# One decoder layer with top-2-of-8 experts on one core: the last 256 tokens go through all eight experts unsorted, the other fifteen blocks are sorted in four chunks

## The chip, the cores and the metric

The kernel runs on one core of one Trainium2 chip. The metric is device time in microseconds (us) of that core. Five engines run their own instruction streams and meet at semaphores: TensorE (PE in the profile, its weight loads PEld), VectorE (DVE), ScalarE (ACT), GpSimd (POOL) and SyncE (SP, which here only issues DMAs).

## What is computed

4096 tokens (64 sequences of 64) of width 128 go through causal self-attention with 16 heads, cross-attention on a context of the same shape, and a mixture of experts, each followed by a residual and a layernorm. The mixture, cut from the reference:

```python
router_weights = jax.nn.softmax(xf @ rw + rb, axis=-1)
topw, topi = jax.lax.top_k(router_weights, K)          # K = 2 of E = 8
topw = jax.nn.softmax(topw, axis=-1)
combine = jnp.zeros((T, E)).at[jnp.arange(T)[:, None], topi].add(topw)
h = jax.nn.gelu(jnp.einsum('td,edf->etf', xf, w1) + b1[:, None, :], approximate=False)
eo = jnp.einsum('etf,efd->etd', h, w2) + b2[:, None, :]
out = jnp.einsum('etd,te->td', eo, combine)
```

The reference runs every token through every expert and weighs six of the eight results with zero. D is 128, the hidden width FF is 512.

## The kernel before, in words

**Blocks, units, slots.** The tokens are 16 blocks of 256. A block is two units of 128 tokens, each once for self- and once for cross-attention. Time is laid out by hand in numbered slots (from -5 to END): every engine's program is a loop over slots, and `slot(g)` of each engine says which steps of which unit it does there. Four slots belong to one block: `unit_at(g)` gives a self-attention unit in the first two and a cross-attention unit, two blocks behind, in the last two. A unit's scores stand in slot g, its exponentials in g+1, its weighting of V in g+2, its output projection and residual in g+3, its normalization in g+4, its transposed rows and router logits in g+5. Up to slot 63 every slot has a unit of scores; after that only slots 66, 67, 70 and 71. `ATTENTION_END` is slot 77.

**Sorted experts.** The blocks are in chunks, `CHUNK = (3, 4, 5, 4)`. When a chunk's last cross-attention is through, it is routed: `route_logits`, `route_probs`, `route_positions`, `route_weights` on VectorE (slots `ROUTE[c]` to `ROUTE[c]`+2, with two exponentials on ScalarE and `ranks` on TensorE) find the two experts of each token and the row at which it stands when tokens are sorted by expert. GpSimd scatters the tokens to those rows of `xs` in DRAM (`scatter`, L716, one indirect DMA for 128 tokens and one of the two picks; three in a slot, or eight from slot 77 on). The sorted rows are worked off in tiles of 128 rows that belong to one expert each. A chunk has `(2 * nt * P + E * (P - 1)) // P` tiles, enough for the worst rounding: 19, 23, 27 and 23, 92 in all. For a tile SP loads the expert's weights (L558, 512 KB, four buffers) and the sorted rows (L567, for two tiles), TensorE turns the rows (L1430), multiplies up in f16 with high and low parts (`up`, L1448 and L1452), ScalarE does the gelu (L862), TensorE multiplies down in f32 (`down`, L1463 and L1466), ScalarE copies (L870), SP stores the result to `ys` (L574). `tile_slots()` spreads a chunk's tiles over the slots up to the next chunk's start; the last chunk's run at four a slot (slots 83 to 88).

**Groups.** A group is a block's last step: GpSimd gathers the two results of each token (`fetch_picks`, L730, four indirect DMAs; it waits until the chunk's last rows are stored, and until the sum of the group two before is done), VectorE adds and takes the statistics (`gather_sum`, two slots later), GpSimd does the reciprocal root (`last_spread`, L736 and L738, three slots later), VectorE normalizes (`final_norm`, four later), GpSimd applies gain and offset and stores (`last_gain`, L744, L747, L750, five later). `group_slots()` sets their slots: 53, 55, 57, then 74, 76, 78, 80, then 85, 87, 89, 91, 93 for chunk 2, and 94 to 97 for chunk 3.

Every engine works through its slots strictly in order. The lines that `group_in` puts in a slot stand, on GpSimd, in the order

```python
if u := unit_at(g - 4):
    gain(u)
for c, n, k in scatters_at(g):
    scatter(c, n, k)
if (f := group_in(g)) is not None:
    fetch_picks(f)
if (f := group_in(g - 3)) is not None:
    last_spread(f)
...
if (f := group_in(g - 5)) is not None:
    last_gain(f)
```

## Time and profile before

| | us |
|---|---|
| median of 3 runs | 808.45 (807.45 to 810.43) |
| the profiled execution's own time | 811.67 |
| its span, first to last instruction | 809.9 |
| PE busy / PEld busy | 571.3 / 449.0 |
| DVE / ACT / POOL busy | 481.6 / 443.9 / 399.4 |
| mean granted TensorE clock | 0.865 |

The span is what the rows below are placed in; the device time of the same execution is 1.8 us longer. "Busy" of PE is the sum of pipelined matmuls and no measure of its peak. In the rows, `w_hl` and `w_in` also stand for buffers that were laid into the room of those tensors: the hidden activations, the gathered rows, the sums and the weight buffers of the tiles. `bank` is PSUM.

### The profile page before, as it was taken

The page shows a single profiled execution, that of the slowest core. Times are in us where ns is not written, and L with a number is a line of the kernel's source. Part 1 is how long each engine was busy: PE and PEld are TensorE (multiplying, and loading weights), DVE is VectorE, ACT ScalarE, POOL GpSimd, SP SyncE. Part 2 cuts the span into 40 slices and gives each one's busy share as a digit, 9 for nine tenths or more (in the row PEclk, how much of TensorE's full clock was granted, in tenths as well). Part 3 has the DMA queues.
Part 4 walks back from the last instruction along what each step waited for, and adds up shares of the span by engine and source line. Part 5 has one row for each costly group of instructions (what it writes and reads, how often), then busy time and mean ns, then how long its engine had stood idle before and what let it go on. Part 6 is the DMA issues. An engine that isn't in the chain of part 4 may idle for free. (4 is left out here: it accounts for less than half of the span.)

```text
span 809.9 us, 20908 instructions
## 1 busy us (share of the span) xinstructions
PE 571.3 (71%) x7708; PEld 449.0 (55%) x7708; DVE 481.6 (59%) x1279; ACT 443.9 (55%) x820; POOL 399.4 (49%) x611
## 2 busy tenths in 40 slices
PE   2676667677677689878998888877778877778100
PEld 1344445445444476756766766656667766777100
DVE  4455887866786777887875788894431152240231
ACT  1324543534333489986997988876674553334000
POOL 7222243323347444435852567548723447671574
PEclk9967986976858999997999998999889999899655
DMA  4352565833133555553755556445546777897110
GB/s 111 103 172 67 147 201 147 275 91 87 37 91 99 173 157 165 144 157 114 216 153 175 163 165 175 139 121 167 154 134 184 240 232 238 275 291 243 43 39 26
DMA packets 140676, 123.85 MB, mean 153 GB/s; under 512 B 12352, under 2 KB 122960, under 8 KB 140576
## 3 DMA queue, kind: packets, MB, share of 16 engines
q1 hardware_dynamic: 135520, 111.75, 46.1%
q0 software_dynamic: 5056, 10.76, 4.6%
q8 instruction: 63, 1.03, 0.5%
q14 instruction: 37, 0.30, 0.1%
HBM read 85.24 MB, written 39.32 MB: 154 GB/s over the span
## 5 line engine op out<-in xcount | busy, mean ns | idle before, releaser
L992 DVE TENSOR_REDUCE row_max<-bank 128x16 bf16<-128x1024 f32 x64 | 78.3, 1223 | 72.0 <-PE bank L1339 71.3
L707 POOL TENSOR_TENSOR prob_lo<-probT,prob_hi 128x384 f16<-128x384 f32 x64 | 70.0, 1093 | 93.2 <-ACT prob_hi L821 92.9
L1387 PE MATMUL bank<-consts,o_n 128*128 128x64 f32 x256 | 47.7, 317 | 85.0 <-DVE o_n L1011 77.6
L1466 PE MATMUL bank<-w_in,w_hl 128*128 128x128 f32 x736 | 106.4, 290 | 0.0
L1387 PEld LDWEIGHTS bank<-consts,o_n 128*128 128x128 f32 x256 | 39.5, 221 | 99.6 <-issue 78.0
L1466 PEld LDWEIGHTS bank<-w_in,w_hl 128*128 128x128 f32 x736 | 93.6, 199 | 0.3
L818 ACT ACTIVATE probT<-bank 128x1024 f32<-128x1024 f32 x64 | 65.6, 1025 | 48.9 <-PE bank L1363 48.4
L730 POOL DMA_INDIRECT w_hl<-ys,pos x64 | 63.3, 989 | 43.7 <-DMA ys<-w_hl 23.5
L693 POOL TENSOR_TENSOR veps<-mv,eps 128x1 f32<-128x1 f32 x64 | 14.4, 224 | 142.4 <-DVE mv L1030 142.3
L862 ACT ACTIVATE w_hl<-bank 128x512 f32<-128x512 f32 x92 | 55.0, 598 | 50.2 <-PE bank L1452 49.3
L1452 PE MATMUL bank<-xT,w_in 128*128 128x128 f16 x1104 | 81.5, 227 | 0.0
L716 POOL DMA_INDIRECT xs<-x_hl,pos x64 | 66.6, 1040 | 29.2 <-issue 18.7
L985 DVE TENSOR_TENSOR prob_lo<-probT,prob_hi 128x640 f16<-128x640 f32 x64 | 63.5, 993 | 22.4 <-ACT prob_hi L821 22.4
L1452 PEld LDWEIGHTS bank<-xT,w_in 128*128 128x128 f16 x1104 | 70.2, 102 | 0.0
L1165 DVE TENSOR_SCALAR w_hl<-w_hl,fmv,frs 128x128 f32<-128x128 f32 x32 | 17.2, 580 | 87.0 <-POOL frs L738 76.5
L1363 PEld LDWEIGHTS bank<-q_st,k_all 128*64 128x64 f16 x2048 | 45.5, 128 | 36.7 <-issue 36.7
L821 ACT ACTIVATE prob_hi<-bank 128x1024 f16<-128x1024 f32 x64 | 65.1, 1018 | 0.0
L830 ACT ACTIVATE oT<-bank 128x128 f32<-128x128 f32 x64 | 17.7, 277 | 77.4 <-PE bank L1400 62.9
L681 POOL TENSOR_TENSOR yg<-yn,ln_g 128x128 f32<-128x128 f32 x64 | 29.6, 462 | 59.9 <-DVE yn L1039 59.8
L1351 PE MATMUL bank<-max_diag,consts_bf 128*128 128x512 bf16 x128 | 47.9, 461 | 10.3 <-DVE max_diag L997 10.3
L997 DVE TENSOR_TENSOR max_diag<-consts_bf,row_max 128x1024 bf16<-128x1024 bf16 x64 | 51.9, 811 | 2.2
L1363 PE MATMUL bank<-q_st,k_all 128*64 128x64 f16 x2048 | 53.1, 214 | 0.0
(149 smaller groups left out, 1532.6 us busy)
## 6 DMA issues: line engine op xcount, KB each, us to landing
w_in<-w_scr SPq DMA_DIRECT2D x92, 512.0 KB, 3.8
q_scr<-q_hl SPq DMA_DIRECT2D x64, 128.0 KB
k_scr<-k_hl SPq DMA_DIRECT2D x64, 128.0 KB
q_st<-q_scr SPq DMA_DIRECT2D x32, 256.0 KB, 3.8
k_all<-k_scr SPq DMA_DIRECT2D x128, 64.0 KB, 2.8
xs_tile<-xs SPq DMA_DIRECT2D x44, 128.0 KB, 3.8
ys<-w_hl SPq DMA_DIRECT2D x44, 128.0 KB
xs<-xs_tile SPq DMA_DIRECT2D x2, 1472.0 KB, 6.8
```

The lines of the kernel that those rows point to most:

```text
L707: pool.tensor_tensor(p_lo[u.buf][:, h, :], probT[u.buf][:, h, :], p_hi[u.buf][:, h, :], ALU.subtract).then_inc(lo_second[u.kind], 1)
L716: pool.indirect_dma_start(xs[c], bass.IndirectOffsetOnAxis(pos[c][:, k, t:t + 1], 0), x2_hl[:, n, :], None).then_inc(scattered[c], 16)
L730: pool.indirect_dma_start(got[f % 2][:, t, k, :], None, ys[c], bass.IndirectOffsetOnAxis(pos[c][:, k, n:n + 1], 0)).then_inc(got_in[f % 2] ...
L818: act.activation(probT[u.buf][:, :, :].rearrange("p h q -> p (h q)"), bank[:, KEYS:KEYS + 2, :].rearrange("p a n -> p (a n)"), ACT.Exp, sc ...
L821: act.activation(p_hi[u.buf][:, :, :].rearrange("p h q -> p (h q)"), bank[:, KEYS:KEYS + 2, :].rearrange("p a n -> p (a n)"), ACT.Exp, sca ...
L862: act.activation(hid[x.par][:, :, :].rearrange("p c t -> p (c t)"), expert_h(x), ACT.Gelu, scale=1 / W1_SCALE).then_inc(h_done, 1)
L985: dve.tensor_tensor(p_lo[u.buf][:, h, :], probT[u.buf][:, h, :], p_hi[u.buf][:, h, :], ALU.subtract).then_inc(lo_first[u.kind], 1)
L992: dve.reduce_max(row_max[u.buf][:, :], bank[:, SC:SC + 2, :].rearrange("p a (h k) -> p (a h) k", k=S), AX.X).then_inc(max_done[a], 1)
L1363: last = pe.matmul(bank[64 * h:64 * h + 64, KEYS + n, 64 * hh:64 * hh + 64], k[:, gg, j, c:c + 64], q[:, gg, c:c + 64], start=False, stop= ...
L1387: last = pe.matmul(turned_o[:, 64 * b:64 * b + 64], o_n[u.buf][:, b, :, :, :].rearrange("p c a d -> p (c a d)"), consts[:, C_DELTA:C_TRI], ...
L1452: last = pe.matmul(v[:, c * P:(c + 1) * P], w1_t[x.wb][:, i, c * P:(c + 1) * P], xT[x.par][:, j * P:(j + 1) * P], start=False, stop=True, ...
L1466: last = pe.matmul(expert_y(x), hid[x.par][:, c, :], w2_t[x.wb][:, c, :], start=False, stop=c == FC - 1, skip_group_check=True)
```

## The change

`CHUNK` becomes `(3, 4, 4, 4, 1)`. The first four chunks (fifteen blocks) are sorted as before, with 19, 23, 23 and 23 tiles, 88 in all. The last block is its own chunk `DENSE`; it is routed (logits, probabilities, the two picks, their weights) but not ranked, scattered, tiled or gathered. Instead `comb` gets each token's weight for every expert, zero where the expert was not picked, and for each expert `last_up` multiplies all 256 tokens by its up weights, `last_gelu` is one gelu over 1024 columns, `last_down` multiplies down, and `add_expert` on VectorE adds the result, times the weight of that expert, to `last_sum`. The eight experts stand in slots 90 to 93, two a slot.

```diff
-CHUNK = (3, 4, 5, 4)
+CHUNK = (3, 4, 4, 4, 1)
 CHUNKS = len(CHUNK)
+DENSE = CHUNKS - 1
...
+DENSE0, DENSE_RATE = TILE_SLOT[-1] + 2, 2
...
 def group_slots():
 
     out = []
-    for c in range(CHUNKS):
-        step = 2 if MOE0[c] < ATTENTION_END - 4 else 1
-        g0 = max([TILE_SLOT[FIRST_TILE[c] + TILES_OF[c] - 1] + 1 + step] + [out[-1] + step for _ in out[-1:]])
-        out += [g0 + step * i for i in range(CHUNK[c])]
-    return out
+    for c in range(DENSE):
+        g = TILE_SLOT[FIRST_TILE[c] + TILES_OF[c] - 1] + 2
+        for i in range(CHUNK[c]):
+            g = max([g] + [out[-1] + (2 if out[-1] < ATTENTION_END else 1) for _ in out[-1:]])
+            out.append(g)
+    return out + [max(out[-1] + 1, DENSE0 + E // DENSE_RATE - 2)]
...
+            def load_dense_weights(x):
+
+                sp.wait_ge(y_ready, x.m - WB + 1)
+                sp.dma_start(w_t[x.wb][:, :], w_scr[x.e * P:(x.e + 1) * P, :]).then_inc(wt_in[x.wb], 16)
...
+            def last_gelu(x):
+                act.wait_ge(dh_ready, x.e + 1)
+                if x.e >= 2:
+                    act.wait_ge(y_ready, x.m - 1)
+                act.activation(last_hid[x.par].rearrange("p c t -> p (c t)"), last_h(x).rearrange("p a n -> p (a n)"), ACT.Gelu,
+                               scale=1 / W1_SCALE).then_inc(dh_done, 1)
...
+            def add_expert(x):
+
+                dve.wait_ge(y_ready, x.m + 1)
...
+                for t in range(PAIRS):
+                    last = dve.scalar_tensor_tensor(last_sum[:, t, :], last_y(x)[:, t * P:(t + 1) * P], comb[:, t, x.e:x.e + 1],
+                                                    x_rows[:, TILES - PAIRS + t, :] if x.first else last_sum[:, t, :], ALU.mult, ALU.add)
+                last.then_inc(dy_added, 1)
...
                 if (f := group_in(g - 4)) is not None:
                     final_norm(f)
+                for x in dense_in(g):
+                    add_expert(x)
                 if (f := group_in(g - 2)) is not None:
-                    gather_sum(f)
+                    if f == NBLK - 1:
+                        dve.wait_ge(dy_added, E)
+                        sum_stats(f, last_sum)
+                    else:
+                        gather_sum(f)
...
+            def last_up(x):
...
+                v = last_h(x).rearrange("p a n -> p (a n)")
+                for c in range(FC):
+                    pe.matmul(v[:, c * BT:(c + 1) * BT], b_all[:, c * P:(c + 1) * P], sel_all[:, 0, x.e:x.e + 1].to_broadcast([P, BT]),
+                              start=c % 2 == 0, stop=True, skip_group_check=True)
+                for c in range(FC):
+                    for i, j in ((0, 0), (0, 1), (1, 0)):
+                        last = pe.matmul(v[:, c * BT:(c + 1) * BT], w1_t[x.wb][:, i, c * P:(c + 1) * P], lastT[:, j, :],
+                                         start=False, stop=True, skip_group_check=True)
+                last.then_inc(dh_ready, 1)
+
+            def last_down(x):
+
+                pe.wait_ge(dh_done, x.e + 1)
+                if x.first:
+                    pe.wait_ge(tx_done, NMOE)
+                elif x.e >= 2:
+                    pe.wait_ge(dy_added, x.e - 1)
+                v = last_y(x)
+                for t in range(PAIRS):
+                    pe.matmul(v[:, t * P:(t + 1) * P], sel_all[:, 1, x.e:x.e + 1].to_broadcast([P, P]), b_all[:, FF:FF + D],
+                              start=t == 0, stop=False, skip_group_check=True)
+                for t in range(PAIRS):
+                    for c in range(FC):
+                        last = pe.matmul(v[:, t * P:(t + 1) * P], last_hid[x.par][:, c, t * P:(t + 1) * P], w2_t[x.wb][:, c, :], start=False,
+                                         stop=c == FC - 1, skip_group_check=True)
+                last.then_inc(y_ready, 1)
```

What the new table of slots does to the order, worked out from its functions. Tiles up to slot 71: 42 before, 50 now. Tiles in slots 72 to 82: 27 before, 15 now. Tiles of chunk 3 in slots 83 to 88: 23 and 23. Chunk 2 is routed in slots 56 to 58 (before 60 to 62), chunk 3 in slots 72 to 74 (before 76 to 78), the last block in slots 76 to 78. The scatters of chunk 3 stand in slots 75 to 80, three a slot (before eight in slot 79 and eight in slot 80). Chunk 2's groups (blocks 7 to 10) stand in slots 84 to 87, chunk 3's (11 to 14) in slots 90 to 93, the last block's in slot 94.

On GpSimd, from the gather of block 6 (before: with all the scatters of chunk 3 behind it; `w_hl<-ys,pos` is a gather, `xs<-x_hl,pos` a scatter, `frs` and `final_var_eps` the spread of a group). Before:

```order
L730 DMA w_hl<-ys,pos 128x128 x4
L716 DMA xs<-x_hl,pos 2944x256 x8
L736 TENSOR_TENSOR final_var_eps<-fmv,eps 128x2
L738 TENSOR_TENSOR frs<-final_var_eps,minus_half 128x2
L744 TENSOR_TENSOR w_hl<-w_hl,ln_g 128x256
L747 TENSOR_TENSOR w_hl<-w_hl,ln_b 128x256
L750 DMA out<-w_hl 128x2x128
L716 DMA xs<-x_hl,pos 2944x256 x8
```

Now, behind the gather of block 6 (slot 74) and the spread of the last unit:

```order
L734 TENSOR_TENSOR yg<-yn,ln_g 128x128
L740 TENSOR_TENSOR x_rows<-yg,ln_b 128x128
L769 DMA xs<-x_hl,pos 2944x256 x3
L789 TENSOR_TENSOR final_var_eps<-fmv,eps 128x2
L791 TENSOR_TENSOR frs<-final_var_eps,minus_half 128x2
L797 TENSOR_TENSOR w_hl<-w_hl,ln_g 128x256
L800 TENSOR_TENSOR w_hl<-w_hl,ln_b 128x256
L803 DMA out<-w_hl 128x2x128
L769 DMA xs<-x_hl,pos 2944x256 x3
L754 TENSOR_TENSOR x_hl<-x_rows,x_hl 128x128
L769 DMA xs<-x_hl,pos 2944x256 x3
```

The rest of chunk 3's scatters (six and one) follow with a spread, a low part and two more gains and stores between them: three gains, two spreads and two low parts in all, where one spread and one gain stood between the scatters before.

On VectorE, in slots 91 to 93 (`tok_in` is `last_sum`, `lg` is `comb`; L1262 to L1247 are `gather_sum`):

```order
L1233 SCALAR_TENSOR_TENSOR tok_in<-bank,lg,tok_in 128x128
L1233 SCALAR_TENSOR_TENSOR tok_in<-bank,lg,tok_in 128x128
L1262 SCALAR_TENSOR_TENSOR w_hl<-w_hl,cw,x_rows 128x128
L1262 SCALAR_TENSOR_TENSOR w_hl<-w_hl,cw,x_rows 128x128
L1262 SCALAR_TENSOR_TENSOR w_hl<-w_hl,cw 128x128
L1262 SCALAR_TENSOR_TENSOR w_hl<-w_hl,cw 128x128
L1242 BN_STATS fst<-w_hl 128x6
L1242 BN_STATS fst<-w_hl 128x6
L1245 COPY carrier<-consts 128x1
L1247 BN_AGGR fmv<-fst 128x2 x2
L1233 SCALAR_TENSOR_TENSOR tok_in<-bank,lg,tok_in 128x128
L1233 SCALAR_TENSOR_TENSOR tok_in<-bank,lg,tok_in 128x128
```

The first two rows are the addition of expert 5, the last two that of expert 6: the sum of block 11 stands between them, and the sum of block 12 behind the addition of expert 7.

## Rows read from the trace of the kernel before

**Rows 1.** Windows: busy of each engine (instructions), granted clock, DMA share, GB/s.

```profile
486.20:604.20 118.00, 92.64 (x1344) 76.28 (x1340) 79.30 (x229) 88.79 (x149) 71.49 (x105) 0.91 0.51 152
656.20:689.20 33.00, 24.22 (x285) 22.80 (x282) 9.23 (x34) 13.31 (x35) 25.84 (x30) 0.95 0.77 238
689.20:751.80 62.60, 50.32 (x601) 47.86 (x601) 13.51 (x51) 26.05 (x67) 32.31 (x40) 0.95 0.82 259
751.80:809.90 58.10, 0.00 (x0) 0.00 (x0) 16.88 (x57) 0.00 (x0) 36.28 (x49) 0.53 0.13 37
```

**Rows 2.** Timeline of the end: start us, us, engine, line, operation, [idle <-releaser].

```profile
751.48 0.28 ACT L870 ACTIVATE w_hl<-bank 128x128 f32<-128x128 f32 x1 [0.72 <-PE bank L1466]
754.14 0.94 POOL L730 DMA_INDIRECT w_hl<-ys,pos  x1 [21.46 <-DMA ys<-w_hl]
...
763.40 1.02 POOL L730 DMA_INDIRECT w_hl<-ys,pos  x1 [0.94 <-DVE w_hl L1146]
...
800.47 0.75 POOL L750 DMA_DIRECT2D out<-w_hl  x1 [0.30 <-POOL w_hl L747]
```

**Rows 3.** Timeline of ScalarE: first gelu of slots 38, 42, 45, 51, 52, 62.

```profile
326.73 0.60 ACT L862 ACTIVATE w_hl<-bank 128x512 f32<-128x512 f32 x1
...
356.81 0.60 ACT L862 ACTIVATE w_hl<-bank 128x512 f32<-128x512 f32 x1
...
389.10 0.60 ACT L862 ACTIVATE w_hl<-bank 128x512 f32<-128x512 f32 x1
...
438.23 0.60 ACT L862 ACTIVATE w_hl<-bank 128x512 f32<-128x512 f32 x1
...
448.54 0.60 ACT L862 ACTIVATE w_hl<-bank 128x512 f32<-128x512 f32 x1
...
534.26 0.60 ACT L862 ACTIVATE w_hl<-bank 128x512 f32<-128x512 f32 x1
```

**Rows 4.** The same for slots 64, 72, 73, 77 and 83.

```profile
551.73 0.60 ACT L862 ACTIVATE w_hl<-bank 128x512 f32<-128x512 f32 x1
...
604.21 0.60 ACT L862 ACTIVATE w_hl<-bank 128x512 f32<-128x512 f32 x1
...
613.99 0.60 ACT L862 ACTIVATE w_hl<-bank 128x512 f32<-128x512 f32 x1 [0.53 <-PE bank L1452]
...
645.05 0.60 ACT L862 ACTIVATE w_hl<-bank 128x512 f32<-128x512 f32 x1 [0.53 <-PE bank L1452]
...
689.23 0.60 ACT L862 ACTIVATE w_hl<-bank 128x512 f32<-128x512 f32 x1 [2.50 <-PE bank L1452]
```

**Rows 5.** Timeline: chunk 3 from its positions to its first rows.

```profile
655.29 0.16 DVE L1115 CAST pos<-cw 128x8 uint32<-128x8 f32 x1
...
656.23 1.01 POOL L716 DMA_INDIRECT xs<-x_hl,pos  x1 [10.48 <-DVE pos L1115]
...
679.10 0.97 POOL L716 DMA_INDIRECT xs<-x_hl,pos  x1 [0.30 <-issue]
...
682.70 0.38 SPq L567 DMA_DIRECT2D xs_tile<-xs  x1
```

**Rows 6.** Groups of instructions, 600 to 810 us: count, busy us, mean ns, idle before.

```profile
L730 POOL DMA_INDIRECT w_hl<-ys,pos x52 | 50.5, 971 | 40.0 <-DMA ys<-w_hl 23.5 <-issue 14.2 <-DVE w_hl L1146 2.4
L750 POOL DMA_DIRECT2D out<-w_hl x13 | 10.4, 798 | 4.1 <-POOL w_hl L747 4.1
L744 POOL TENSOR_TENSOR w_hl<-w_hl,ln_g 128x256 f32<-128x256 f32 x13 | 9.4, 723 | 0.1
L738 POOL TENSOR_TENSOR frs<-final_var_eps,minus_half 128x2 f32<-128x2 f32 x13 | 9.3, 715 | 1.0
```

**Rows 7.** Timeline of TensorE: 12 up matmuls, 4 down matmuls (8 records), two of 512 columns.

```profile
748.61 0.83 PE L1452 MATMUL bank<-xT,w_in 128*128 128x128 f16 x12
...
749.33 1.11 PE L1466 MATMUL bank<-w_in,w_hl 128*128 128x128 f32 x8
...
305.19 0.61 PE L1351 MATMUL bank<-max_diag,consts_bf 128*128 128x512 bf16 x2
```

More of the change, by code:

```diff
@@ L152 @@
 OPEN = [SCATTER[c] + -(-2 * NT[c] // scatters_in(SCATTER[c])) for c in range(CHUNKS)]
[L153 removed]
+MOE0 = [o + 2 for o in OPEN[:DENSE]]
 TAIL_RATE = 4
@@ L175, in __init__ @@
         self.m = m
-        self.c = next(c for c in reversed(range(CHUNKS)) if m >= FIRST_TILE[c])
+        self.c = next(c for c in reversed(range(DENSE)) if m >= FIRST_TILE[c])
         self.k = m - FIRST_TILE[self.c]
@@ L211, in asked_at_open @@
 def asked_at_open(slot):
-    for c in range(CHUNKS):
+    for c in range(DENSE):
         if OPEN[c] == slot:
@@ L261, in cleared_at @@
 def cleared_at(slot):
-    return next((c for c in range(CHUNKS) if CLEAR_SLOT + CLEAR_EVERY * c == slot), None)
+    return next((c for c in range(DENSE) if CLEAR_SLOT + CLEAR_EVERY * c == slot), None)
 def scatters_at(slot):
-    for c in range(CHUNKS):
+    for c in range(DENSE):
         n = scatters_in(SCATTER[c])
@@ L761, in slot @@
                     scatter(c, n, k)
-                if (f := group_in(g)) is not None:
+                if (f := group_in(g)) is not None and Unit(CROSS, Block(f), 0).chunk() < DENSE:
                     fetch_picks(f)
@@ L870, in copy_y, with last_turned @@
                 act.activation(y_t[x.yb][:, x.half, :], expert_y(x), ACT.Copy).then_inc(y_done, 1)
+            def last_turned():
+                act.wait_ge(yT_done[CROSS], TILES)
+                act.wait_ge(q_out[SELF], 32 * NBLK)
+                for p in range(PAIRS):
+                    last = act.activation(lastT[:, 0, p * P:(p + 1) * P], x2_tile[p][:, :], ACT.Copy)
+                last.then_inc(lastT_hi, 1)
+            def last_gelu(x):
[4 more added lines that the diff above has]
+                               scale=1 / W1_SCALE).then_inc(dh_done, 1)
             def tile_step(x):
@@ L939, in slot @@
                     copy_turned(Tile(FIRST_TILE[c]))
+                if g == ATTENTION_END:
+                    last_turned()
+                for x in dense_in(g):
+                    last_gelu(x)
             for g in range(FIRST, END + 1):
@@ L1282, in found_at @@
                 def found_at(q, k):
-                    if (c := routed_at(q, 2)) is not None:
+                    if (c := routed_at(q, 2)) is not None and c < DENSE:
                         return route, ROUTE_STEPS * c + RANKS_READ
@@ L1549, in slot @@
                     turn_tile(Tile(FIRST_TILE[c]))
+                for x in dense_in(g):
+                    if x.first:
+                        last_up(x)
+                    if y := x.near(1):
+                        last_up(y)
+                    last_down(x)
             for g in range(FIRST, END + 1):
```

133 lines of the change are left out of this document (102 added, 31 removed).

## The prediction

> **What bounds the kernel now.** I read the windows first, then the timeline of the end, then the first gelu of each slot as a clock of the hand-made slots, then the chain that leads to chunk 3. The windows [rows 1] show four regimes. While attention runs (486 to 604 us) no engine is full: TensorE, ScalarE and VectorE are at two thirds to four fifths, and each slot is a chain through all of them. From 656 to 752 us only tiles run; DMA is at 0.77 to 0.82 and TensorE's weight loads at 0.69 to 0.77, so a tile costs transfers and TensorE at once. From 751.8 us on TensorE does nothing for 58 us; GpSimd works 36 us of it. The end [rows 2] is GpSimd's order: the last tile's copy ends at 751.76, the gathers of chunk 3 can start only at 754.14 because the last rows of `ys` must have landed, the second group's gather waits for VectorE, and the last store is issued at 800.47, ending at 801.22. From there to the end of the span it is 8.7 us, which the change leaves alone. So the time of before is: T, the end of the last sorted tile (751.8), plus 49.5, plus 8.7. I work out what T and the 49.5 become.
>
> **T, step by step.** The change removes four sorted tiles (92 to 88), moves eight into slots 52 to 71, and moves chunk 3's routing and scatters forward.
>
> (a) Eight more tiles under attention. A slot with one tile took 7.52 us in the mean (326.73 to 356.81, four slots [rows 3]); slot 51, with two, took 10.31, so a second tile costs 2.8 there. It cannot cost less than TensorE's own 0.83 + 1.11 = 1.9 us [rows 7]. I take 2.4, between the two since slot 51 also opened a chunk: 8 x 2.4 = +19.2 (ends 15.5 and 22.3).
>
> (b) Chunk 2's routing moves from slots 60 to 62 into full slots. Chunk 1's, in full slots, made slots 42 to 44 take 32.3 where three plain ones take 22.6: 9.7 more [rows 3]. Chunk 2's left slots 62 and 63 at 17.5 for 15.0: 2.4 more [rows 3, 4]. The difference of 7.3 is the upper end, nothing the lower; chunk 1's slots carried other work too (the first scatters), so I take +4. The extra 27 operations of the last block's routing on VectorE and its two exponentials fall in slots 76 to 78, where VectorE is at 0.28 [rows 1]; they cost nothing in the sum. If that cover were gone it would be some 5 us.
>
> So slot 72's first gelu moves from 604.2 [rows 4] to 627.4.
>
> (c) From there to chunk 3's positions. Slot 72 took 9.78 us with three tiles [rows 4]; with one, 9.8 - 2 x 2.8 = 4.2. Before, slot 77's first gelu (645.05 [rows 4]) stood 10.4 us ahead of the positions (655.29 plus 0.16 [rows 5]); now slot 73 holds two tiles, and the last unit's residual and statistics stand ahead of the positions on VectorE. I take 12.8 (ends 10.4 and 16). Positions at 627.4 + 4.2 + 12.8 = 644.4, 11.0 earlier than before.
>
> (d) GpSimd's scatters. Before, the first was issued 0.8 us behind the positions, and the sixteen ended at 680.07, 23.8 us after the first began, with one spread and one gain between them [rows 5]. Now they wait behind the last unit's gain, for which VectorE must first finish the routing, a normalization, a sum and the unit's own normalization: I take 6 us for the 0.8 (ends 0.8 and 8). Between them stand two more gains with their store, one more spread, two low parts: a gain is 2 x 0.72 + 0.80 + 0.4 of issue = 2.6, a spread 0.95 [rows 6], a low part 0.5 by estimate; 5.2 + 0.95 + 1.0 = 7.2, so 31.0 (ends 29 and 35). Last scatter issued by 644.4 + 6 + 31.0 = 681.4; the rows were asked for 2.6 us behind that before (682.70 [rows 5]), so at 684.0 now: 1.3 us **later**, though the positions are 11 us earlier. Three scatters a slot on an engine with gathers and gains in its way is the price.
>
> (e) The 23 tiles of chunk 3. From 682.70 to T it was 69.1 us. SP had waited on the scatters with weights queued behind the wait; now TensorE comes to this point early and the first tiles' weights are there. I take off two tiles' transfers, 5 us: 64 (ends 60 and 69). T = 684.0 + 64 = 748.0, 3.8 earlier. Four tiles fewer at 3 us each would be 12; eight of them go to the steps above.
>
> What TensorE's clock does here: its granted clock was 0.53 in the window in which it was idle and 0.95 where tiles ran [rows 1], so an idle stretch before chunk 3 starts the first tile at the lower of its levels (1.2 of 2.4 GHz), 1.9 us more for a tile; that is inside the upper end of (e). The Trainium skill says the same of an idle stretch (TensorE: Matmul & The Clock Gate, "The HAM clock gate"), and by it this change, which opens a gap there, pays something; the trace agrees.
>
> **The end.** An expert costs TensorE: up, 16 matmuls of 256 columns. Two of 512 took 0.61 [rows 7]; with the fill of a lone one taken off, about 0.21 for 512, so 0.107 each and 1.7 us. Down: twice a tile's, 16 records at 0.12, 1.94, and two biases 0.1. Together 3.8, eight of them 30 us. Weights (512 KB) have a whole expert's time each, and land. Now GpSimd, from T = 0. A group's four gathers are 4 x 0.97 + 0.3 between = 5.0 [rows 6].
> - Group 11's gathers 2.4 to 7.1, spread, gain, group 12's gathers to 15.7, gain to 18.3. As before.
> - Group 13's gathers wait for the sum of group 11. That now stands on VectorE behind the addition of expert 5, which TensorE ends at 5.2 + 5 x 3.8 = 24.2: sum at 26.3, gathers 26.5 to 31.2. **GpSimd stands for 8 us.**
> - Group 12's sum stands behind expert 7 (TensorE done at 30.1): 32.1. Gathers of 14 from 34.1 to 38.8, behind a gain.
> - Then only spreads, sums and gains in turn on GpSimd: gain 11 ends at 46.1, 12 at 49.7, 13 at 53.3, 14 at 55.9, 15 at 58.5.
>
> Before, the last ended at 49.5. So +9.0 (ends +4, if the gains run into each other less, and +13, if an expert takes 4.5). TensorE's 30 us are hidden; what they delay is VectorE's sums, and through them the gathers.
>
> **Sum.** -3.8 + 9.0 = +5.2 on the profiled execution's 811.67: 816.9. That execution lay 3.2 above the median of the three runs, so against the median, 808.45 + 5.2 = 813.7.
>
> **Rivals.**
> 1. *Faster: the scatters do not decide.* If the positions come early enough, or GpSimd's additions fall in waits it has anyway, chunk 3 starts when TensorE gets there. Slots 72 to 82 took 85.0 us for 27 tiles [rows 4], 3.15 each; 15 tiles take 47, so chunk 3's first gelu would be at 627.4 + 47.2 = 674.6 and not at 689.2: 14.6 gained, 9.0 lost at the end, 808.45 - 5.6 = 802.9. It decides once (c) and (d) together are 13 us shorter than I have them. For it: the trace's slots leave GpSimd much idle. Against it: 31 us of its own work in a row cannot be hidden behind 11 tiles at 3.15. Halfway there gives 808.
> 2. *No difference: every term of T at its low end.* (a) -3.7, (b) -4, (c) -2.4 against my values, with (d) and (e) kept: about 10 less at most; half of them 808 to 809.
> 3. *Slower, TensorE's experts set the end.* If an expert takes twice as long, at the lower clock or because VectorE's additions hold the next one (TensorE's down waits for the addition two before), the sum of group 12 comes 30 us later and the time is about 840. Against it: an addition is short beside 3.8, and TensorE is never idle there.
> 4. *The change does not do what it says*: the order of the instructions shows the eight experts, no scatter or gather for block 15, and 88 tiles. I give it nothing.
>
> **How the numbers follow.** A measurement can tell about 0.5%, 4 us, from no change: 804.4 to 812.5 is "same". The forecast with its own ends covers 808 to 822 and has 0.55, some of it below 812.5. Rival 1 has 0.18, rival 2 0.24, rival 3 0.03. Slower by over 0.5%: 0.48. Within: 0.34. Faster: 0.18. The range reaches down to rival 1's full gain, leaving a part of it out, and up to the upper ends of (b), (e) and the end together: 802 to 823.
>
> **What would show it.** Right: slot 72's first gelu near 627; the last scatter of chunk 3 at 680 or later with TensorE idle for several us before the next tile; T near 748; a wait of GpSimd's gather on VectorE's sum of 6 us or more while the experts run; 30 to 33 us of experts; the last store issued 57 to 59 behind T. Wrong: chunk 3's first tile before 680, scatters done with TensorE still in chunk 2, or a last store under 52 us behind T.

## The result and the profile after

Before 807.92 us (median of 20 runs, 802.52 to 810.43), after 811.86 us (20 runs, 804.18 to 817.33): ratio 1.0056, 95% interval 1.0032 to 1.0079. The change makes the kernel about 0.6% slower. The profiled execution of after took 811.17 us with a span of 809.4; that of before took 811.67 and 809.9 and lay 3.7 above its own median, so the two traces end together where the medians are 4 us apart. A ratio leaves out the runs that lie over 1.5% above the fastest of their kernel, a median leaves out none, so the two can differ (the medians of e1 and e2 below give 0.9986 and 1.0089, their ratios are 0.9941 and 1.0038).

Windows of after, with the columns of [rows 1]: attention until 620, chunk 2's rest and chunk 3's routing (620 to 690), chunk 3's tiles, the experts, the end.

```profile
486.20:620.00 133.80, 102.84 (x1498) 84.78 (x1493) 78.96 (x228) 96.50 (x169) 76.88 (x113) 0.94 0.54 164
620.00:650.00 30.00, 22.08 (x223) 20.20 (x224) 19.64 (x84) 15.17 (x33) 17.00 (x26) 0.83 0.49 152
650.00:690.00 40.00, 28.27 (x319) 27.20 (x316) 6.97 (x33) 19.60 (x45) 23.89 (x28) 0.83 0.71 222
690.00:745.00 55.00, 45.46 (x556) 42.60 (x557) 10.69 (x42) 23.22 (x60) 15.46 (x21) 1.00 0.86 270
745.00:780.00 35.00, 25.76 (x237) 24.33 (x235) 10.17 (x36) 6.85 (x7) 22.87 (x27) 0.94 0.33 103
780.00:809.00 29.00, 0.00 (x0) 0.00 (x0) 9.34 (x33) 0.00 (x0) 15.86 (x26) 0.50 0.08 25
```

Timeline of ScalarE in after: first gelu of slots 52, 72 and 83, then the last sorted gelu and the last copy of a tile. These answer to [rows 3, 4] and the first of [rows 2].

```profile
445.43 0.60 ACT L915 ACTIVATE w_hl<-bank 128x512 f32<-128x512 f32 x1
...
619.25 0.60 ACT L915 ACTIVATE w_hl<-bank 128x512 f32<-128x512 f32 x1
...
683.55 0.60 ACT L915 ACTIVATE w_hl<-bank 128x512 f32<-128x512 f32 x1 [1.32 <-PE bank L1577]
...
738.52 0.60 ACT L915 ACTIVATE w_hl<-bank 128x512 f32<-128x512 f32 x1 [0.62 <-PE bank L1577]
...
740.53 0.28 ACT L923 ACTIVATE w_hl<-bank 128x128 f32<-128x128 f32 x1 [0.73 <-PE bank L1591]
```

Slots 52 to 72 take 173.82 us where they took 155.67. Slots 72 to 83 take 64.3 for 15 tiles, where they took 85.0 for 27. T, the end of the last sorted tile, is 740.81; it was 751.76.

Timelines of VectorE, GpSimd, SyncE and TensorE in after, from chunk 3's positions to its first rows; they answer to [rows 5].

```profile
636.61 0.16 DVE L1187 CAST pos<-cw 128x8 uint32<-128x8 f32 x1
...
642.55 1.05 POOL L769 DMA_INDIRECT xs<-x_hl,pos  x1 [0.29 <-issue]
...
672.71 0.99 POOL L769 DMA_INDIRECT xs<-x_hl,pos  x1 [0.30 <-issue]
...
669.82 1.51 SPq L601 DMA_DIRECT2D w_in<-w_scr  x2
677.06 0.90 SPq L615 DMA_DIRECT2D xs_tile<-xs  x2
...
679.28 0.39 PE L1555 MATMUL bank<-ident_f,xs_tile 128*128 128x128 f16 x2 [7.74 <-DMA xs_tile<-xs]
```

TensorE stands 7.74 us for chunk 3's first rows. The window right behind that wait:

```profile
679.28:683.50 4.22, 4.22 (x31) 4.16 (x32) 0.00 (x0) 0.98 (x3) 0.00 (x0) 0.50 0.53 171
```

So the granted clock is 0.50 for the first 4.2 us behind the wait, 1.2 GHz of 2.4, and 0.98 from there to 690. The 0.83 of the window from 620 to 650 lies 20 us ahead of this wait and is not its doing.

The end, on GpSimd and VectorE; the first, third and last rows answer to [rows 2].

```profile
744.92 1.01 POOL L783 DMA_INDIRECT w_hl<-ys,pos  x1 [32.88 <-DMA ys<-w_hl]
...
765.15 0.61 DVE L1233 SCALAR_TENSOR_TENSOR tok_in<-bank,lg,tok_in 128x128 f32<-128x128 f32 x2 [3.09 <-PE bank L1631]
765.67 0.61 DVE L1262 SCALAR_TENSOR_TENSOR w_hl<-w_hl,cw,x_rows 128x128 f32<-128x128 f32 x2
...
767.71 0.98 POOL L783 DMA_INDIRECT w_hl<-ys,pos  x1 [6.45 <-DVE w_hl L1262]
...
800.32 0.75 POOL L803 DMA_DIRECT2D out<-w_hl  x1 [0.29 <-POOL w_hl L800]
```

VectorE adds expert 5 at 765.15 and only then sums block 11; GpSimd's gather for block 13 waited 6.45 us for that sum. The last store ends at 801.07, 60.3 behind T. Before, that was 49.5 (801.22 less 751.76). So T came 10.95 earlier, the end is 10.8 longer, and nothing is left in the profiled pair.

### The profile page after: what moved, and what is told of

Its sections match the earlier page's. It is cut to its first block and busy times, and to the rows that moved or that the text cites. A ratio compares the mean times of both kernels' runs of the same rounds, so it can differ in the third digit from the quotient of the medians.

```text
span 809.4 us, 21265 instructions
## 1 busy us (share of the span) xinstructions
PE 593.2 (73%) x7870; PEld 468.5 (58%) x7870; DVE 484.9 (60%) x1319; ACT 452.9 (56%) x824; POOL 390.1 (48%) x603
## 5 line engine op out<-in xcount | busy, mean ns | idle before, releaser
L1591 PE MATMUL bank<-w_in,w_hl 128*128 128x128 f32 x704 | 103.7, 293 | 0.0
L1512 PEld LDWEIGHTS bank<-consts,o_n 128*128 128x128 f32 x256 | 38.4, 215 | 94.0 <-issue 68.8
L871 ACT ACTIVATE probT<-bank 128x1024 f32<-128x1024 f32 x64 | 65.6, 1024 | 47.3 <-PE bank L1488 46.7
L783 POOL DMA_INDIRECT w_hl<-ys,pos x60 | 59.1, 985 | 67.6 <-DMA ys<-w_hl 42.9
L1591 PEld LDWEIGHTS bank<-w_in,w_hl 128*128 128x128 f32 x704 | 91.1, 202 | 0.3
L1577 PE MATMUL bank<-xT,w_in 128*128 128x128 f16 x1056 | 76.3, 224 | 0.0
L915 ACT ACTIVATE w_hl<-bank 128x512 f32<-128x512 f32 x88 | 52.6, 597 | 36.5 <-PE bank L1577 36.1
L769 POOL DMA_INDIRECT xs<-x_hl,pos x60 | 61.6, 1027 | 17.8 <-issue 17.8
L1577 PEld LDWEIGHTS bank<-xT,w_in 128*128 128x128 f16 x1056 | 65.5, 100 | 0.0
```

The costliest lines, as they stand in the source:

```text
L769: pool.indirect_dma_start(xs[c], bass.IndirectOffsetOnAxis(pos[c][:, k, t:t + 1], 0), x2_hl[:, n, :], None).then_inc(scattered[c], 16)
L783: pool.indirect_dma_start(got[f % 2][:, t, k, :], None, ys[c], bass.IndirectOffsetOnAxis(pos[c][:, k, n:n + 1], 0)).then_inc(got_in[f % 2] ...
L871: act.activation(probT[u.buf][:, :, :].rearrange("p h q -> p (h q)"), bank[:, KEYS:KEYS + 2, :].rearrange("p a n -> p (a n)"), ACT.Exp, sc ...
L915: act.activation(hid[x.par][:, :, :].rearrange("p c t -> p (c t)"), expert_h(x), ACT.Gelu, scale=1 / W1_SCALE).then_inc(h_done, 1)
L1512: last = pe.matmul(turned_o[:, 64 * b:64 * b + 64], o_n[u.buf][:, b, :, :, :].rearrange("p c a d -> p (c a d)"), consts[:, C_DELTA:C_TRI], ...
L1577: last = pe.matmul(v[:, c * P:(c + 1) * P], w1_t[x.wb][:, i, c * P:(c + 1) * P], xT[x.par][:, j * P:(j + 1) * P], start=False, stop=True, ...
```

## The experiments

My theory was the prediction's: chunk 3 waits for GpSimd's scatters, and the end is longer because sums stand behind the experts' additions on VectorE. Rivals: something else holds chunk 3; or the pass through the experts itself sets the end. Each group of runs has its own runs of the kernel before beside it (806.06 us for e1 to e4, 807.44 for e6 to e8, 806.26 for e9 to e11, 809.01 for e12 and e13), so ratios are what is compared.

### The order of VectorE's sums (e1)

```diff
@@ slot(g), for x in dense_in(g): add_expert(x)
+                    if x.e == 1:
+                        gather_sum(NBLK - 5)
+                    if x.e == 3:
+                        gather_sum(NBLK - 4)
...
-                    else:
+                    elif f not in (NBLK - 5, NBLK - 4):
                         gather_sum(f)
```

> Only VectorE's order in the end differs from the changed kernel: the sum of block 11 stands behind the addition of expert 1 (not 5) and that of block 12 behind expert 3 (not 7). Theory (GpSimd's gathers wait for VectorE's sums, which wait for the experts): the 6 us wait of the gather of block 13 and what follows of it go, the last store comes 50 to 52 us behind T instead of 58, and the time is 6 to 8 us shorter than the changed kernel, 803 to 806. Rival (TensorE's 30 us of experts, or GpSimd's own work, set the end): within 2 us of the changed kernel, 810 to 814. T itself stays in both.

Measured: 804.89 us, ratio 0.9941 (0.9898 to 0.9983), where the changed kernel has 1.0056. GpSimd in e1, the first gather behind T and the last store:

```profile
745.62 1.01 POOL L783 DMA_INDIRECT w_hl<-ys,pos  x1 [32.83 <-DMA ys<-w_hl]
...
794.83 0.75 POOL L803 DMA_DIRECT2D out<-w_hl  x1 [0.29 <-POOL w_hl L800]
```

From the first gather to the last store's issue it is 49.2 us, where after has 55.4. Moving two sums takes back the gather's wait of 6.45, and the change's loss with it. The end is still a little longer than expected: the last store ends 54.7 us behind T, where 50 to 52 was the forecast.

### What holds chunk 3 (e2, e9)

e2 gives chunk 3's scatters eight a slot, so that they stand in two slots instead of six.

```diff
-        n = scatters_in(SCATTER[c])
+        n = LATE_SCATTERS if c == DENSE - 1 else scatters_in(SCATTER[c])
```

> Only the scatters of chunk 3 move: eight in slot 75, eight in slot 76, ahead of two gains, a spread and two low parts of GpSimd; tile slots and everything else as in the changed kernel. Theory (the scatters end last and hold chunk 3's first tile): they end about 9 us earlier, TensorE's idle time before chunk 3 shrinks from some 11 us to 2 or 3, T and the time fall by 6 to 9 us, 803 to 806. Rival (chunk 3 is held by TensorE's queue or by the weights' transfers): the scatters end 9 us earlier but the time stays within 2 us, 810 to 814.

Measured: 813.23 us, ratio 1.0038 (0.9994 to 1.0083): nothing gained. SyncE's queue and TensorE in e2:

```profile
670.75 0.38 SPq L622 DMA_DIRECT2D ys<-w_hl  x1
673.78 1.46 SPq L601 DMA_DIRECT2D w_in<-w_scr  x2
675.35 0.90 SPq L615 DMA_DIRECT2D xs_tile<-xs  x2
...
680.68 0.40 PE L1555 MATMUL bank<-ident_f,xs_tile 128*128 128x128 f16 x2 [4.12 <-DMA xs_tile<-xs]
```

The last scatter was issued at 664.10, 8.6 us earlier than in after, but SyncE asked for the rows at 675.35, 1.7 earlier: before them in its queue stand a store that waits for a tile's end and weights that wait for a free buffer. TensorE's wait fell from 7.74 to 4.12 us. It was not worth anything: slots 77 to 78 took 9.1 us where after has 4.8, and from slot 72 to the last sorted gelu e2 needs 121.5 us and after 119.3. The edit made that loss itself. These are VectorE's normalization of a group, in after and in e2, and TensorE's wait behind it in e2:

```profile
647.25 1.56 DVE L1275 TENSOR_SCALAR w_hl<-w_hl,fmv,frs 128x128 f32<-128x128 f32 x2 [2.64 <-POOL frs L791]
```

```profile
652.29 1.54 DVE L1275 TENSOR_SCALAR w_hl<-w_hl,fmv,frs 128x128 f32<-128x128 f32 x2 [9.05 <-POOL frs L791]
...
659.27 0.37 PE L1555 MATMUL bank<-ident_f,xs_tile 128*128 128x128 f16 x2 [7.00 <-ACT w_hl L923]
```

On GpSimd the group's spread now stands behind eight scatters and not three. VectorE waits 9.05 us for it where after has 2.64, the last block's routing stands behind that, ScalarE's exponential behind the routing, and TensorE stands 7.00 us at the place where it stands 2.72 in after. TensorE's two waits together are 11.1 us in e2 and 10.5 in after. So e2 does not clear the scatters: it moved a wait from one place to another. In after SyncE had issued the weights ahead of the rows by 671.33 and could ask for the rows only at 677.06, so there the scatters held them for up to 5.7 us.

e9 is e2 with chunk 3's first rows asked for at the head of slot 81 instead of behind that slot's stores and weights. The edit does the same for the first rows of chunks 0 to 2, in slots 31, 49 and 65, which the text that I put on record does not say.

```diff
+                by_weights, by_rows = asked_at_open(g)
+                for x in by_rows:
+                    load_pair_rows(x)
                 for x in tiles_in(g):
...
-                by_weights, by_rows = asked_at_open(g)
                 for x in by_weights:
                     load_tile_weights(x)
-                for x in by_rows:
-                    load_pair_rows(x)
```

> The run e2 (scatters of chunk 3 in two slots), and SyncE asks for chunk 3's first rows at the head of slot 81 instead of behind that slot's stores and weights. In e2 the scatters ended at 665.1, but SyncE reached the rows at 675.35, behind a store at 670.75 and weights at 673.78 that wait for TensorE; TensorE stood 4.1 us for these rows. Theory (SyncE's order, not the scatters, now holds chunk 3): the rows are asked at 668 to 671, TensorE's wait for them of 4.1 us goes, chunk 3 starts and ends 3 to 5 us earlier, ratio 1 to 0.5% below e2's 1.0038. Rival: the rows' arrival is bound by transfers that are under way (weights, stores of chunk 2); asked earlier, they land no earlier, and TensorE waits as long.

Measured: 806.56 us, ratio 1.0023 (0.9990 to 1.0057), not to be told from e2. SyncE and ScalarE in e9:

```profile
668.99 0.40 SPq L615 DMA_DIRECT2D xs_tile<-xs  x1
671.29 1.50 SPq L601 DMA_DIRECT2D w_in<-w_scr  x2
...
680.04 0.60 ACT L915 ACTIVATE w_hl<-bank 128x512 f32<-128x512 f32 x1 [4.52 <-PE bank L1577]
```

The rows are asked for 6.4 us earlier than in e2, and TensorE's wait for them is gone. Another of 3.9 us stands in its place, ahead of the first up-projection of chunk 3, which the profile gives to "issue"; the tile's weights had been asked for at 671.29. So half of the theory held (the queue's order held the rows) and half of the rival (something else was due within 4 us). Which transfer it was I did not settle. The wait that e2 brought in is still there, 6.59 us, so that TensorE's waits add up to 10.5 us again, and slots 72 to 83 take 64.3 us as in after. Neither run shows what early scatters and early rows are worth without that wait. What they do show is that chunk 3 hangs on a chain in which several steps are ready within 4 us of each other, and that GpSimd's order reaches TensorE in two places.

### Which chunk gives up the block (e3)

The kernel before has chunks of (3, 4, 5, 4) blocks, the changed one (3, 4, 4, 4, 1): the dense block came out of chunk 2. e3 takes it out of the last sorted chunk.

```diff
-CHUNK = (3, 4, 4, 4, 1)
+CHUNK = (3, 4, 5, 3, 1)
```

> The chunks are 3, 4, 5, 3 and the last block: chunk 2 is routed in slots 60 to 62 as in the kernel before and its 27 tiles come in slots 70 to 80, so that slots up to 71 hold 42 tiles as before, and chunk 3 has 12 scatters and 19 tiles. Theory (eight tiles under attention cost 2.3 us each there, full slots make routing dearer, and chunk 3's positions come later by both): slot 72's first gelu about 18 us earlier than in the changed kernel, but 35 tiles between slots 72 and the end of chunk 2, at 2.3 to 3.1 each, and groups of chunk 1 among the scatters on GpSimd; T within 5 us of the changed kernel's, the time 806 to 816. Rival (the tiles under attention are nearly free, only the late ones cost): slot 72 moves by less than 8 us and the time rises by 20 us or more.

Measured: 808.85 us, ratio 1.0037 (1.0003 to 1.0072). Windows of e3, then its gathers from 690 to 810 us (instructions, busy us, mean ns, idle time before them and what ended it):

```profile
620.00:650.00 30.00, 23.70 (x284) 21.54 (x283) 8.04 (x40) 17.28 (x40) 23.44 (x27) 1.00 0.81 253
650.00:690.00 40.00, 31.77 (x404) 29.84 (x403) 10.10 (x40) 19.66 (x48) 18.11 (x25) 1.00 0.89 275
```

```profile
L783 POOL DMA_INDIRECT w_hl<-ys,pos x26 | 25.0, 960 | 41.4 <-DVE w_hl L1262 35.0 <-issue 6.1 <-DMA ys<-w_hl 0.3
```

Slot 72 comes 151.8 us behind slot 52 where after has 173.8, as expected. The hole ahead of chunk 3 is closed: 404 matmuls from 650 to 690 us where after has 319, clock 1.00 for 0.83. The last sorted gelu comes at 721.39, 17 us earlier than in after. The time gets none of it, since GpSimd's gathers now wait 35.0 us for VectorE's sums: the last store is issued at 793.73, 72 us behind that gelu. What is won ahead of T is handed back behind it. So 808.85 lies in the range that was expected, but T does not: it was to stay within 5 us of the changed kernel's and came 17.1 earlier.

### The end in order of readiness (e4, e6, e7, e11)

In e4 both engines' steps from slot 90 on are written out as lists. Variance, gain and store of the blocks that are complete go ahead of the gathers that wait for the last rows, and each addition (A) and sum (S) stands where its input is there.

```diff
+DVE_END = [(v[0], int(v[1:])) for v in
+           "N9 N10 A0 A1 S11 A2 S12 N11 A3 N12 S13 A4 A5 S14 A6 N13 A7 Q15 N14 N15".split()]
+POOL_END = [(v[0], int(v[1:])) for v in
+            "R10 G8 G9 G10 F11 F12 R11 F13 R12 F14 G11 R13 G12 R14 G13 R15 G14 G15".split()]
...
```

(N: final norm, S: sum of gathers, A: addition of an expert, Q: statistics of the last block, R: spread, the reciprocal root of the variance, G: gain and store, F: gathers.)

> From slot 90 on VectorE and GpSimd get an order written out by hand: on GpSimd the spreads and gains of blocks 8 to 10 ahead of the gathers that wait for chunk 3's last rows, then gathers, spreads and gains in the order in which they can run; on VectorE the sums between the additions of the experts. Theory (the end is GpSimd's order, TensorE's experts are cover): the last store comes about 40 us behind T instead of 58, 16 to 19 us shorter than the changed kernel, 793 to 797. Rival (the experts' 30 us plus a last group of 10 set it, or the gathers' landing does): 48 us or more behind T, 802 or more.

Measured: 795.87 us, ratio 0.9858 (0.9801 to 0.9914).

```profile
743.16 1.04 POOL L788 DMA_INDIRECT w_hl<-ys,pos  x1 [23.18 <-DMA ys<-w_hl]
...
781.51 0.76 POOL L808 DMA_DIRECT2D out<-w_hl  x1 [0.29 <-POOL w_hl L805]
```

38.4 us from the first gather to the last store, where after has 55.4. Of these 17 us, 6 are the sums of e1; the rest is above all work of blocks 8 to 10 that GpSimd did in after behind gathers it had stood 32.88 us for (here it stands 23.18).

Does that need a dense block? e6 is the **kernel before** with its end ordered in the same way, nothing else.

```diff
+DVE_END = [(v[0], int(v[1:])) for v in
+           "N9 S10 N10 S11 N11 S12 S13 N12 S14 N13 S15 N14 N15".split()]
+POOL_END = [(v[0], int(v[1:])) for v in
+            "F11 R10 G9 G10 R11 G11 F12 F13 R12 F14 R13 F15 G12 R14 G13 R15 G14 G15".split()]
...
```

> The kernel before, without any dense block; only the order of its end is changed in the same way as in the run e4: what is ready (variance, gains and store of blocks 9 to 11, sum of block 11) goes ahead of block 12's gathers, which wait for the last expert rows, and behind them each step stands where its input is there. If the 13 us that e4 gained come from the order alone (theory): GpSimd has behind T 16 gathers of 1.26 us, 4 variances of 0.95 and 4 gains with store of 2.6, or 34.3 us, and some 4 us of waits, where it has 49.5 now: 796 to 800 us, ratio about 0.99, and the block through all experts is then worth nothing or up to 4 us by itself. Rival: the gain of e4 needs the dense block (its additions free VectorE and GpSimd of a gather group); then this stays at 804 to 808.

Measured: 795.37 us, ratio 0.9845 (0.9808 to 0.9883).

```profile
748.85 1.03 POOL L737 DMA_INDIRECT w_hl<-ys,pos  x1 [11.13 <-DMA ys<-w_hl]
...
782.71 0.76 POOL L757 DMA_DIRECT2D out<-w_hl  x1 [0.29 <-POOL w_hl L754]
```

The theory held: the gain is the order's, and with chunks as the change sets them the dense block (the last block, sent through all experts) brings nothing: it costs 0.6% in the old order, and in the new one e4 and e6 are not to be told apart.

e7 puts e3 and e4 together.

> Chunks (3, 4, 5, 3, 1) as in the run e3, with the end in order of readiness as in e4. In e3 the last sorted gelu came 17 us earlier than in the changed kernel (721.4 against 738.5) and the end did not follow: GpSimd waited 35 us there for sums that stand behind the experts' additions on VectorE. Theory: the order of the end takes these waits away; T about 725, experts' additions until 725 + 30 to 34, then the last block's sum, variance and gains, some 8 us: 772 to 784 us. Rival: the experts' chain itself (TensorE, ScalarE and VectorE in turn) took 38 us in e3 without any order at fault, or the transfers of the earlier chunk are the bound: 785 to 797.

Measured: 779.03 us, ratio 0.9644 (0.9599 to 0.9689). GpSimd in e7:

```profile
729.74 1.04 POOL L788 DMA_INDIRECT w_hl<-ys,pos  x1 [0.31 <-issue]
...
763.56 0.78 POOL L808 DMA_DIRECT2D out<-w_hl  x1 [0.29 <-POOL w_hl L805]
```

GpSimd no longer waits for T (its last copy ends at 723.32): it gets to the gathers only at 729.74. The runs of three kinds of chunks and two orders together:

| chunks | order as it was | order of readiness |
|---|---|---|
| (3, 4, 5, 4), no dense block | 1 (before) | 0.9845 (e6) |
| (3, 4, 4, 4, 1) | 1.0056 (after) | 0.9858 (e4) |
| (3, 4, 5, 3, 1) | 1.0037 (e3) | 0.9644 (e7) |

Taking a block out of the last chunk and making it dense is worth 2% (16 us) where the end is in order; every other cell hides that. Between the executions of e6 and e7, 15.6 us of the gain stand from slot 72's first gelu to T (131.7 us for 46 tiles, 147.4 for 50) and 4.2 between slots 52 and 72, while the end from T to the last store is 4.0 longer.

e11 moves additions ahead of sums that wait for gathers, since in e7 TensorE stood for them.

```diff
-"N8 S10 N9 S11 N10 N11 A0 A1 S12 A2 S13 N12 A3 N13 S14 A4 N14 A5 A6 A7 Q15 N15"
+"N8 S10 N9 S11 N10 N11 A0 A1 A2 S12 A3 S13 N12 A4 N13 A5 S14 A6 N14 A7 Q15 N15"
```

> e7 with VectorE's order set again by what is ready: in e7 TensorE stood for the additions of experts 2 to 5, which stood behind sums that waited for gathers (3.5, 2.7 and 2.0 us of waits). Here each addition goes ahead of the sum it stood behind. Theory (the chain of experts sets e7's end: last addition 758.5, last store 763.6): the last addition comes 3 us earlier and the time falls to 774 to 777 us. Rival: GpSimd's own 26 us behind its first gather end at 755.7 and the sums come later now, so that they hand the time back: 778 to 781.

Measured: 775.68 us, ratio 0.9650 (0.9609 to 0.9691). The trace shows the step (last addition 754.8 for 758.5, last store 761.07 for 763.56, though the first gather was 0.9 later), but the ratio is e7's: 3 us are less than the intervals can tell.

### Are the experts hidden? (e13)

e13 is e11 with experts 4 to 7 left out for the last block: their weights, matmuls, gelus and additions.

> e11, in which the last block goes through experts 0 to 3 alone: experts 4 to 7 are left out for its 256 tokens, so their weights' loads, matmuls, gelus and additions too. Theory (behind the last tile GpSimd's gathers, variances and stores set the end, and the experts lie beside them): of the 15 us that four experts take, the end gets back only what VectorE's order gives, 1 to 3 us: 773 to 776. Rival (the experts' chain sets the end): 8 to 12 us less, 764 to 768.

Measured: 776.38 us, ratio 0.9598 (0.9568 to 0.9627). GpSimd's first gather of chunk 3 and its last store in e13:

```profile
738.51 1.04 POOL L791 DMA_INDIRECT w_hl<-ys,pos  x1 [0.30 <-issue]
...
768.57 0.78 POOL L811 DMA_DIRECT2D out<-w_hl  x1 [0.29 <-POOL w_hl L808]
```

From there to the last store's issue it is 30.1 us; in e11 30.4 (730.65 to 761.07). Half of the experts gone, the end is as long, and the time is e11's within the intervals (their ratios differ by 0.5%, 4 us, where the rival had 8 to 12). The theory held for e11's chunks and order: the experts lie beside GpSimd's gathers, and it is GpSimd that sets the end.

### Tiles under attention (e8, e12)

e8 is e4 with three tiles fewer ahead of slot 72.

```diff
+        if c == DENSE - 2:
+            late = 72 - g0
+            out += [g0 + i for i in range(late)] + [72 + i * (n - late) // (TILES_OF[c] - late) for i in range(TILES_OF[c] - late)]
+        else:
+            out += [g0 + i * n // TILES_OF[c] for i in range(TILES_OF[c])]
```

> e4, and of chunk 2's 23 tiles only five (one a slot) before slot 72 and 18 in slots 72 to 82, where the changed kernel has 8 before: three tiles less in the slots with attention. Theory (a tile under attention delays the last logits by 2.3 to 2.8 us): positions of chunk 3 come 7 to 8 us earlier, the three tiles fill TensorE while the rows of chunk 3 are fetched; T 4 to 8 us earlier, 788 to 792 us against e4's 796. Rival: chunk 3's rows are asked for by SP only behind the tiles' own weights and stores, so that T stays: 794 to 798.

Measured: 793.56 us, ratio 0.9795 (0.9749 to 0.9840). e4's interval overlaps it, so this is inconclusive; slots 52 to 72 took 168.9 us for e4's 174.1, 1.7 a tile, and from slot 72 to the last sorted gelu it needs 3.8 more (123.3 for 119.5).

e12 is e4 with chunk 2's tiles beginning in slot 72: 42 tiles ahead of it as in the kernel before, where e4 has 50.

```diff
-MOE0 = [o + 2 for o in OPEN[:DENSE]]
+MOE0 = [31 + 2, 49 + 2, 72, 83]
```

> e4 (the changed kernel's chunks (3, 4, 4, 4, 1), the end in order of readiness) with chunk 2's tiles beginning in slot 72 instead of 67, so that chunk 1's spread over five more slots: 42 tiles stand before slot 72, as in the kernel before, where the changed kernel has 50. Nothing else is moved. Theory (it is the eight tiles brought under attention that eat what the smaller last chunks bring): first gelu of slot 72 some 18 us earlier than the changed kernel's, counted from slot 52; the 46 tiles behind it then take 127 us as in e7, and the end is 5 to 9 us longer than e7's for the fourth block of the last chunk: 784 to 790 us, against e4's 796. Rival: what e7 gained is the smaller last chunk itself (its rows are scattered in 12 steps of GpSimd instead of 16 and asked two slots earlier), and the eight tiles are only moved from one place to another: 792 to 797.

Measured: 797.72 us, ratio 0.9867 (0.9830 to 0.9905). First gelu of slot 83 and the last sorted gelu in e12:

```profile
682.14 0.60 ACT L923 ACTIVATE w_hl<-bank 128x512 f32<-128x512 f32 x1 [1.40 <-PE bank L1587]
...
740.85 0.60 ACT L923 ACTIVATE w_hl<-bank 128x512 f32<-128x512 f32 x1 [1.04 <-PE bank L1587]
```

From slot 52 to 72 e12 takes 14.8 us less than e4 (159.3 for 174.1), and from there to the last sorted gelu 16.5 more (136.1 for 119.5); slot 83 comes 236.6 us behind slot 52, in e4 237.5. The rival held in this: the eight tiles are only moved.

It did not hold in full that e7's gain is the smaller last chunk. First gelu of slot 72 in e12, and in e7:

```profile
604.78 0.60 ACT L923 ACTIVATE w_hl<-bank 128x512 f32<-128x512 f32 x1
```

```profile
591.59 0.60 ACT L923 ACTIVATE w_hl<-bank 128x512 f32<-128x512 f32 x1
```

Both have 42 tiles ahead of slot 72 and 46 behind. From slot 52 to 72 e7 takes 151.8 us, 7.4 less than e12; in the tables of slots the two differ there only in chunk 2's routing and scatters, which e12 has in slots 56 to 64 and e7 from slot 60 on. From slot 72 to the last sorted gelu e7 takes 129.4, 6.6 less: in e7 the last scatter is issued at 645.99 (in e12 at 670.96), with 27 tiles of chunk 2 to cover it. That chunk 2 is larger and that the last one is smaller, these runs do not tell apart.

### All blocks sorted, a small last chunk (e10)

e10 has chunks (4, 4, 5, 3), no dense block, the end in order of readiness.

> All sixteen blocks sorted, no dense block: chunks (4, 4, 5, 3), the end in order of readiness as in e6. The counterpart of e7: as many tiles under attention (42 before slot 72 in both), a last chunk of three blocks in both, but 92 tiles against e7's 88 and no pass through all experts. Theory (the dense block is worth nothing by itself, since four tiles of 2.8 us are exchanged for eight experts of 3.8 us, and GpSimd and the last additions then set the same end): T at 736, 26.8 us of GpSimd behind its first gather as in e7, last store at 764: 775 to 783 us, the same as e7's 779. Rival (a last block without sorting takes work off the end): 784 to 792 here.

Measured: 807.36 us, ratio 1.0002 (0.9971 to 1.0032). The theory fell, 28 us off. The profiled execution took 818.3 us, 10.9 above e10's median and 44 more than e7's, so any stretch of it may be long by itself. First gelu of slots 52 and 72 in e10:

```profile
461.65 0.60 ACT L872 ACTIVATE w_hl<-bank 128x512 f32<-128x512 f32 x1
...
620.64 0.60 ACT L872 ACTIVATE w_hl<-bank 128x512 f32<-128x512 f32 x1
```

Against e7 it is 8.7 us late at slot 39, takes 13.2 more from there to slot 52 and 7.1 more to slot 72: chunk 0 with four blocks opens at slot 39 instead of 33, so that the same 42 tiles stand in fewer slots. It takes another 15.7 from slot 72 to T (147.5 for 131.7), where e10 has 50 tiles and e7 has the 46 that a dense block leaves. Behind T the two are alike (40.4 and 41.0 us to the end of the last store). So e10 was not the counterpart I took it for, and it does not show that the dense block is worth nothing: e6, with four blocks in its last chunk and 50 tiles behind slot 72 too, takes 147.4 there. How much of e7's gain is the four tiles and how much the chunks is open.

## Why the prediction was right, point by point

The forecast was 813.7 us against a before of 808.45, a loss of 5.2; the loss measured is 3.9. The mechanism is the one that was forecast, a smaller gain ahead of T than the loss behind it, but that the number is so near is in part luck: (a) and (b) were 5.05 us too dear, (c) to (e) 1.0 too cheap and the end 1.8, and the last two cancel half of the first. Counted from slot 52, T came 7.8 earlier and the end is 10.8 longer, a loss of 3.0 in the pair of traces. Each step against its own row:

- **(a) and (b), slot 72: too large by 5.05 us, nearly all of it in (a).** 23.2 was forecast from slot 52 to 72, 18.15 came. e12 tells the two apart. Against e4 it has eight tiles fewer there: 14.8 us, 1.85 a tile where I took 2.4, and a little under the lower end of 1.94 that I gave it. So "it cannot cost less" was wrong: TensorE's idle times in a slot take even a tile's own work in part. Against before it has the same tiles and chunk 2's routing in full slots: 3.6 us where I took 4. But that near hit is two things. e7, with the same tiles and chunk 2 routed where before routes it, takes 151.8 us, 3.8 less than before; it has chunk 0's groups a slot earlier, and what makes the difference is not tested. Against e7, e12 takes 7.4 more, which is the 7.3 that I had as the upper end.
- **(c), positions 17.0 behind slot 72's gelu:** 636.77 less 619.25 is 17.5. Right.
- **(d), the scatters:** first 5.8 us behind the positions (6), all sixteen 31.15 (31.0), rows asked for 3.4 behind them (2.6). The sizes are right, and so is the reading as far as it goes: the weights ahead of the rows were out by 671.33 and the rows were asked for at 677.06, so the scatters held them for up to 5.7 us. That the 5.7 can be had by placing the scatters closer, as "three scatters a slot is the price" suggests, e2 does not bear out: it took 8.6 us off them and made TensorE wait 4.3 longer for the last block's routing.
- **The last block's routing in slots 76 to 78**, forecast at nothing: in after TensorE stands 2.72 us there for ScalarE, which has the last block's exponential and two table loads ahead of a tile's copy. It cost nothing in the sum, since a wait of 7.74 for the rows followed; e2 shows that it is a cost as soon as it grows.
- **(e), 64 us to T:** 740.81 less 677.06 is 63.75. Right. T lies 7.2 under the 748.0 forecast: 5.05 from (a) and (b), 3.1 since this execution was that much ahead at slot 52 already, less 1 from (c) to (e).
- **The gap and the clock.** TensorE idled 7.74 us, and for 4.2 us behind it the granted clock was 0.50: 12 up matmuls took 1.49 us where [rows 7] has 0.83, eight down records 2.02 where it has 1.11, 1.6 us for that tile where I had 1.9. The Trainium skill (TensorE: Matmul & The Clock Gate, "The HAM clock gate") has the array at its lower clock when idle; the traces agree.
- **The end, +9.0:** it was +10.8. GpSimd stood 6.45 for the sum of block 11 (8 forecast), the first gather started 4.1 behind T instead of 2.4 (the last rows' store was issued at 740.83, beside three loads of the experts' weights), and the mechanism, sums behind additions, is what e1 took out alone. The last store was issued 59.5 behind T, just past the 57 to 59 named.
- **Experts:** forecast 3.8 us each and 30 in all; their additions come 3.7 apart (761.44 and 765.15). TensorE's time for them is hidden, as forecast; what is not hidden is the order that their additions force on the sums.
- **Rivals.** Rival 1 (scatters do not decide, 802.9) did not come: slots 72 to 83 took 64.3 us for 15 tiles, not 47, in after and in e9, where the wait for the rows is gone. They are not bound by their tiles; TensorE stands there for the last block's routing and, in after, for the rows. Rival 2 (every term low) came by half: 5.05 of its 10 us, with (c) not low and the end 1.8 above its forecast. Rival 3 (the experts twice as long) fell: they took 3.7 us each at a granted clock of 1.00.
- **The signs named.** TensorE's gap (7.74 us), the gather's wait (6.45) and the last store (59.5 behind T) came as named or within a microsecond. Slot 72's gelu (619.25 for 627), the last scatter (672.7 for 680 or later) and T (740.8 for 748) came 7 to 8 early; 3.1 of that is this execution's lead at slot 52, the rest nearly all (a). Chunk 3's first rows were turned at 679.28, which by the letter is under the 680 that was named as a sign of being wrong.

What the prediction did not see: the same end, put in order, gives 1.5% to the kernel *before*, and the change's choice of chunk costs 2% against e7. The first was there to read: GpSimd stood 21.46 us ahead of its first gather [rows 2] with finished blocks waiting in its queue behind it.

## What to carry to other kernels

When an engine with an in-order queue stands long for one input, look at what is queued behind that wait and is ready: moving it ahead was worth more (12 us) than the change itself. Take work off the chunk whose end sets the end, not off an earlier one (e7 against e4), and judge such a change together with the order of what follows it: the same block was worth +0.6%, 0 or -2% by chunk and order. A wait that is removed is worth only the distance to the next thing that is due; in two edits here scatters ended 8.6 us and rows were asked for 6.4 us earlier, and nothing was won. And when steps are moved ahead in a queue, look at what they are moved ahead of: eight scatters in front of one spread made TensorE stand 7.00 us for 2.72.
